# Order of work in units without an edge tile, waits on the first tile's rows, and one load semaphore in layer B

**Profile.** One profiled execution on the slowest core, in us unless ns is written; L12 is line 12 of the kernel. 1 busy time (PEld: TensorE's weight loads), 2 busy tenths in 40 slices (PEclk: granted clock), 3 DMA queues, 4 the chain that ended last, 5 costly groups with the idle time before them and its releaser, 6 DMA issues.

```text
span 1380.2 us, 31832 instructions
## 1 busy us (share of the span) xinstructions
PE 1245.5 (90%) x7663; PEld 993.2 (72%) x7663; DVE 1067.9 (77%) x3953; ACT 963.4 (70%) x2060; POOL 918.2 (67%) x942
## 2 busy tenths in 40 slices
PE   2899999999869999999994799999999999999982
PEld 1788777777658777777773477777777777777761
DVE  4566666666539999999997178888888888888876
ACT  0344444444427777777776469999999999999986
POOL 3777777777477777777776777776666666666100
PEclk9999999999989999999997899999999999999986
DMA  3898988989678888888884456776767776667531
GB/s 96 264 296 280 282 276 277 287 282 280 200 229 243 279 272 272 262 272 268 274 272 155 147 182 204 216 217 210 214 210 215 213 213 211 213 213 214 164 118 74
DMA packets 196948, 312.73 MB, mean 227 GB/s; under 512 B 33662, under 2 KB 68972, under 8 KB 196898
## 3 DMA queue, kind: packets, MB, share of 16 engines
q1 hardware_dynamic: 166642, 250.15, 54.1%
q0 software_dynamic: 30112, 61.84, 18.2%
q10 hardware_dynamic: 144, 0.20, 0.1%
HBM read 209.61 MB, written 102.45 MB: 226 GB/s over the span
## 4 chain that ended last, share of the span: by engine, by line
PE 56%; DMA 12%; issue 11%; DVE 10%; POOL 7%; ACT 3%; DVEq 1%; SPq 0%; POOLq 0%; ACTq 0%
POOL xsrc L1177 7%; PE bank L909 6%; PE bank L971 6%; PE bank L982 6%; DMA xsrc<-in_x,index 6%; PE bank L957 6%; DMA xsrc<-h,index 4%; PE bank L918 4%; PE bank L929 4%; PE bank L994 3%; PE bank L1016 3%; PE bank L1004 3%; PE bank L1007 3%; PE bank L1006 3%; PE bank L951 3%
## 5 line engine op out<-in xcount | busy, mean ns | idle before, releaser
L1177 POOL DMA_INDIRECT xsrc<-h,index x270 | 268.2, 993 | 95.9 <-issue 69.2
L1053 ACT ACTIVATE outt<-ysum,off,rstd 128x128 f32<-128x128 f32 x784 | 322.8, 489 | 3.9 <-DVE off L652 3.9
L1068 ACT ACTIVATE hid<-bank,columns 128x512 f32<-128x512 f32 x196 | 134.7, 687 | 269.8 <-PE bank L918 267.2
L1177 POOL DMA_INDIRECT xsrc<-in_x,index x270 | 256.6, 950 | 89.1 <-issue 65.8
L610 DVE TENSOR_SCALAR sel<-consts,dst_local 128x188 f32<-128x188 f32 (+6 forms) x1026 | 291.4, 311 | 0.2 <-issue 0.2
L909 PE MATMUL bank<-sel,xsrc 128*128 128x188 f32 (+6 forms) x1368 | 227.6, 306 | 51.8 <-DMA xsrc<-h,index 26.9
L929 PEld LDWEIGHTS bank<-weights_all,hid 128*128 128x128 f32 x1568 | 206.9, 192 | 81.8 <-issue 79.0
L1177 POOL DMA_INDIRECT esrc<-x,tile_index x196 | 186.4, 951 | 101.7 <-issue 54.0
L909 PEld LDWEIGHTS bank<-sel,xsrc 128*128 128x128 f32 x1368 | 205.2, 192 | 61.5 <-issue 45.8
L1177 POOL DMA_INDIRECT edst<-x,tile_index x196 | 201.0, 1026 | 63.6 <-issue 58.8
L617 DVE BATCH_NORM_STATS2 stats<-ysum 128x6 f32<-128x256 f32 x588 | 222.6, 420 | 3.4
(11 more groups left out here) (125 smaller groups left out, 1989.5 us busy)
## 6 DMA issues: line engine op xcount, KB each, us to landing
xin<-in_node_tiles SPq DMA_DIRECT2D x98, 256.0 KB, 4.6
xin<-h SPq DMA_DIRECT2D x98, 256.0 KB, 3.1
xres<-in_x SPq DMA_DIRECT2D x98, 256.0 KB, 3.5
xin<-x SPq DMA_DIRECT2D x98, 256.0 KB, 3.2
h<-outt SPq DMA_DIRECT2D x97, 256.0 KB
x<-outt SPq DMA_DIRECT2D x97, 256.0 KB
out_dram<-outt SPq DMA_DIRECT2D x97, 256.0 KB
xsrc<-msgs SPq DMA_DIRECT2D x270, 64.0 KB
```

The source lines that it names most:

```text
L1053: last = a.activation(outt[u % L["outs"]][:, j, :], value[:, j, :], ACT.Identity, bias=ln["off"][:, c:c + 1], scale=ln["rstd"][:, c:c + 1])
L1068: a.activation(hid[s][:], by_j(banks[2 + s]), ACT.Relu, bias=L["b1"][:, 0:1]).then_inc(L["hid"], 1)
L1177: g.indirect_dma_start(dest, None, rows, bass.IndirectOffsetOnAxis(ap=index, axis=0)).then_inc(done, 16)
```

**Old kernel.**

| what | before |
|---|---|
| time, median of 3 runs | 1385.51 us (1384.91 to 1387.3) |
| the profiled execution | 1382.08 us, span 1380.2 us |
| TensorE busy | 1245.5 us (90%) |
| VectorE busy | 1067.9 us (77%) |
| ScalarE busy | 963.4 us (70%) |
| GpSimd busy | 918.2 us (67%) |
| mean granted TensorE clock | 0.975 |

**Task.**

```python
def gin_conv(x, W1, b1, W2, b2):
    agg = segment_sum(x[src], dst, 50000)
    return relu((x + agg) @ W1 + b1) @ W2 + b2
h = relu(gin_conv(x, W1a, ...))                 # layer A
h = relu(gin_conv(h, W1b, ...))                 # layer B
x = layernorm(x + h)
# layer C
gate = sigmoid(x[src] @ Ws + bs + x[dst] @ Wd + bd + attr @ Wa + ba)
msg = gate * (x[src] @ Wm + bm)
agg = segment_sum(msg, dst, 50000)
h = silu(concatenate([x, agg], -1) @ W1 + b1)
x1 = layernorm_affine(x + h @ W2 + b2, gamma, beta)
return layernorm(x + x1)
```

**Change tried.** In units that have no edge tile, ScalarE does the hidden activation of the pair's second group and the copy of the next pair's nodes ahead of the first layer norm; in units with one the order stays. After the last pair, VectorE carries the chain of scales to its end before it goes on to gamma and the residual. The four gathers of the first tile's source rows signal a semaphore each, and TensorE waits for one before each transpose. In layer B the two loads of a group signal one semaphore, and both TensorE and VectorE wait for both loads.

```diff
--- before.py
+++ after.py
@@ -315,8 +315,8 @@
                     "gathered": slot_sems(f"{name}_gathered"), "stored": slot_sems(f"{name}_stored", outs)}
 
         GIN = "index built agg hT mm1 hid mm2 out"
-        A = {**layer_sems("a", GIN + " y"), "x": x, "w1": weights["W1a"], "b1": bias["b1a"], "w2": weights["W2a"], "norm": False, "any": False, "no": 0, "banks": 2, "sels": 2}
-        B = {**layer_sems("b", GIN + " y stats chain normed", outs=BODY), "res": slot_sems("b_res", BODY),
+        A = {**layer_sems("a", GIN + " y"), "x": x, "w1": weights["W1a"], "b1": bias["b1a"], "w2": weights["W2a"], "norm": False, "loads": 1, "any": False, "no": 0, "banks": 2, "sels": 2}
+        B = {**layer_sems("b", GIN + " y stats chain normed", outs=BODY), "loads": 2,
              "x": h1, "w1": weights["W1b"], "b1": bias["b1b"], "w2": weights["W2b"], "b2": brow_bf["b2b"], "norm": True, "any": False, "no": 1, "banks": SLOTS, "sels": 2}
         C = {"name": "c", "outs": SLOTS, **sems("c", "index built edgeT edges logits gatemm half msgT msgmm msg xT xTs sumT aggT w1 hid w2 y "
                                       "stats chain normed wb y2 stats2 out"),
@@ -326,6 +326,7 @@
 
         T = {"stored": slot_sems("t_stored", UNITS), **sems("t", "product copied")}
         TILES_IN = [len(range(s, TILES, UNITS)) for s in range(UNITS)]
+        first_rows = slot_sems("c_first_rows", J)
         A_any, B_any, C_any = ({**L, "any": True} for L in (A, B, C))
         G = sems("any", "filled zero turn index wide across same again repeats keep rows att summed old new scattered")
         s_any = sem("s_any")
@@ -742,7 +743,7 @@
                     scales = Scales(ln_of(ended[1]) if ended else None, pairs_upto(*ended) if ended else 0, L, PAIR, waits, at=0 if odd else FIRST_LINKS)
                     if last := group_at(r, u, 3):
                         lr, lu = last
-                        dve.wait_ge(L["res"][lu], 16 * (lr + 1))
+                        dve.wait_ge(L["in"][lu], 16 * L["loads"] * (lr + 1))
                         dve.wait_ge(L["mm2"], upto(lr, lu))
                         v.scalar_tensor_tensor(ysum[:, lu], by_j(banks[4 + lu % SLOTS]), 0.0, xres[lu][:], ALU.max, ALU.add).then_inc(L["y"], 1)
                     scales.go()
@@ -796,6 +797,8 @@
                     for i in range(2):
                         build(member(after, i), C, scales.go)
                         scales.go()
+                if last and not pair:
+                    scales.end()
                 if scaled:
                     for i in range(2):
                         g = member(scaled, i)
@@ -908,7 +911,7 @@
                             for n, r0, r1, _ in pieces_of(*now):
                                 last = te.matmul(acc[:, :, r0:r1], xsrc[:, ring(u, n), :], sel[u % 2][:, :, r0:r1], start=(r0 == 0), stop=(not L["norm"] and r1 == P))
                         if L["any"] or L["norm"]:
-                            pe.wait_ge(L["in"][u], 16 * (now[0] + 1))
+                            pe.wait_ge(L["in"][u], 16 * L["loads"] * (now[0] + 1))
                         for j in range(J) if L["any"] or L["norm"] else ():
                             last = te.matmul(acc[:, j, :], xin[u][:, j, :], ident, start=L["any"], stop=(L["any"] or j == J - 1), is_transpose=True)
                         last.then_inc(L["agg"], 1)
@@ -985,12 +988,15 @@
                 if tile:
 
                     s = tile[1]
-                    pe.wait_ge(C["gathered"][s], (tile[0] + 1) * (16 * 2 * J))
+
+                    pe.wait_ge(C["gathered"][s], (tile[0] + 1) * (16 * 2 * J) - (16 * J if s == 0 else 0))
                     for rows, b in ((esrc, 0), (edst, 1)):
                         if b == 1 and (not isinstance(r, int) or unit_number(*tile) > 0):
 
                             pe.wait_ge(C["msg"], unit_number(*tile))
                         for j in range(J):
+                            if isinstance(r, int) and unit_number(*tile) + b == 0:
+                                pe.wait_ge(first_rows[j], 16)
                             ins = te.transpose(by_j(banks[b])[:, j, :], rows[s][:, j, :], ident)
                         ins.then_inc(C["edgeT"], 1)
                 if pair:
@@ -1140,12 +1146,16 @@
                     a.activation(gate[:], by_j(banks[3]), ACT.Tanh, bias=half_gate_bias[:, 0:1], scale=0.5)
                     act.wait_ge(C["gatemm"], unit_upto(*tile))
                     a.activation(half_msg[:], by_j(banks[0]), ACT.Identity, bias=half_bm[:, 0:1], scale=0.5).then_inc(C["half"], 1)
-                first_normed(0, range(J))
-                first_normed(1, range(2))
+                if tile:
+                    first_normed(0, range(J))
+                    first_normed(1, range(2))
                 if pair:
                     hidden(member(pair, 1), 1)
                 if after:
                     nodes(member(after, 0), 0)
+                if not tile:
+                    first_normed(0, range(J))
+                    first_normed(1, range(2))
                 first_normed(1, range(2, J))
                 if tile:
                     act.wait_ge(C["msgmm"], unit_upto(*tile))
@@ -1200,7 +1210,8 @@
                 s = tile[1]
                 rows = (esrc, edst)[c]
                 for j in range(J):
-                    by_index(rows[s][:, j, :], nodes, tile_index[s][:, c, j:j + 1], C["gathered"][s])
+                    done = first_rows[j] if isinstance(tile[0], int) and unit_number(*tile) + c == 0 else C["gathered"][s]
+                    by_index(rows[s][:, j, :], nodes, tile_index[s][:, c, j:j + 1], done)
 
             def gather_first_tiles(B, C):
 
@@ -1321,7 +1332,7 @@
                 if number(r, u) >= BODY if isinstance(r, int) else True:
                     sp.wait_ge(B["y"], upto(r, u) - BODY)
                 sp.dma_start(xin[u][:], node_rows(sums if B["any"] else h1, r, u)).then_inc(B["in"][u], 16)
-                sp.dma_start(xres[u][:], node_rows(x, r, u)).then_inc(B["res"][u], 16)
+                sp.dma_start(xres[u][:], node_rows(x, r, u)).then_inc(B["in"][u], 16)
 
             def step_c(C, r, u):
                 regular = not C["any"]
```

**Outcome.** Run time stayed within half a per cent, down by 0.47%.

| what | before | after |
|---|---|---|
| time, median of 5 runs | 1384.91 us (1382.56 to 1387.3) | 1378.55 us (1377.02 to 1379.12) |
| ratio to before, 95% interval | 1 | 0.9953 (0.9938 to 0.9968) |
| span of the profiled execution | 1380.2 us | 1375.2 us |

The change makes the kernel faster by 6.4 us by the medians, and by 4.4 to 8.6 us by the interval of the ratio. The five runs of the kernel before include the three of its page. The page of the kernel after (busy time, share of the span, instructions) shows about the same busy time on every engine as before: VectorE's differs by 0.2 us and TensorE's by 0.4 us.

What follows compares the result with a forecast made beforehand. In the last three units without an edge tile no engine is full; a dependency running round between the engines bounds them. Terms 4.5 + 0.2 + 0.7 = 5.4 us, from 1385.5 to 1380.1 us, range 1377.0 to 1383.6.

Steps and rivals of the forecast that it cites:

- main term: Last three units with nodes but no edge tile: hid first lets TensorE's second layer of group 1 start earlier, 4.5 us together.
- delayed normalizing: Same three units: the normalizing moved behind hid is needed only by the next unit's VectorE, late enough; no loss counted.
- early end of the chain of scales: After the last pair: VectorE's 0.83 us wait for ScalarE goes, but small steps lose their cover; 0.2 us gained.
- first tile's transposes: Start of layer C: three of eight transposes can run before the first tile's last gather lands, 0.7 us gained.
- merged semaphore of layer B: Layer B: TensorE waits for both loads, but its list of waits names no load of layer B; nothing counted.
- rival: Layer B: second load lands late, stopping TensorE 0.4 us for each of 98 groups; costs 39 us, 1419 us; chance 4 in 100.

**Why the prediction was right, and what it left out.**

The time came out inside the predicted range, faster as forecast, and by 6.4 us where 5.4 us were forecast. Term by term:

- The main term was a wait on ScalarE in the last three units that have nodes and no edge tile. There ScalarE applied six pieces of the first layer norm (2.4 us) before the hidden activation that TensorE's second layer of group 1 waits for. The forecast put the waste, from the end of VectorE's sum of group 0 to the start of that second layer, at 4.5 us (1.2, 1.5 and 1.8), and took it to vanish. It was right in its cause and nearly in its size: in the traces this wait fell from 1.16, 1.82 and 1.82 us to 0.15 us each, 4.35 us together. That the sizes agree so closely is in part luck: the middle unit was guessed 0.3 us too low, and 0.45 us of handover that stays was counted as gained. This is the main cause of the measured gain: with ScalarE's new order alone, and nothing else of the change, the kernel ran 4.4 us faster (2.8 to 5.9), and every one of the three waits was down to 0.15 us. With everything but that order, the waits were back at 1.15, 1.81 and 1.83 us. The step that the delayed normalizing comes early enough for the next unit held too: beside the wait and the second layer each unit takes as long as before (8.67 us in the first).
- The step that is missing from the sum is TensorE's clock. The forecast took the second layer of each unit to be as long as before. In the profiled execution of before it ran at a granted clock of 0.50 and 0.54 in the first two of the three units, and in that of after at 0.96 and 1.00; that alone is 1.94 us between these two traces (5.87 us of second layers against 3.93 us). That TensorE's idle waits there cost time through the clock was shown on the old order: with these waits filled by two or three matmuls that nobody reads, the second layers began as late as before and still ran at 1.00, and the kernel gained 1.7 us (0.3 to 2.9). That the new order removes this loss as a rule is not shown: with the order alone, two of the three second layers still ran at 0.57 and 0.64 and took 1.36 us longer than in the changed kernel. In the first unit of the changed kernel it was a matter of timing: the clock fell there too, but only as the second layer ended (0.50 from 1334 to 1336 us), where it cost the unit nothing. How much of the measured 6.4 us is the clock stays open.
- The early end of the chain of scales was put at 0.2 us, as the balance of a wait of 0.83 us and small operations that lose their cover. It was nearly right: from the last sum to the end the kernel takes 22.65 and 22.66 us with it, and 22.90 to 22.95 us in the three traces without it, 0.25 us less.
- The first tile's transposes, three of which can run before the last gather has landed, were put at 0.7 us. From the landing of layer B's last store to the first tile's message matmuls, less what the Wd matmuls took beyond 0.86 us, it is 15.09, 15.06 and 15.10 us in the three traces without the separate waits and 14.50 and 14.48 us in the two with them: 0.6 us. The profiled execution got only 0.12 us of it, as TensorE's clock rose later there (0.69 over the Wd matmuls, against 1.00 before) and these took 1.33 us. That clock moved in the kernels without the change as well (0.86, 0.97 and 1.57 us for these matmuls, against 1.33 and 1.63 us with it), so these traces do not tell whether it takes the gain back as a rule.
- The merged semaphore of layer B, by which TensorE waits for both loads of a group, was put at nothing, with a rival in which the second load comes late and 39 us are lost. From its first to its last sum, layer B takes 345.9 and 346.7 us with one semaphore and 345.7 to 347.1 us with two, and TensorE's list of waits has no load of layer B. The rival falls.

The terms that do not depend on the clock give 4.35 + 0.25 + 0.6 = 5.2 us, within the interval of 4.4 to 8.6 us. What the other three parts add to the order in time is less sure. With everything but ScalarE's order, the kernel was 2.2 us faster than before (1.0 to 3.6), where the last two of these terms allow 0.85 us and the clock of its three second layers gave 0.45 us in its trace; no row shows the rest as an effect of the change. The gains of 6.4 us for the whole and 4.4 us for the order alone come from two rounds in which the kernel before itself differed by 2.6 us (1384.91 and 1382.36 us), and their intervals overlap; by the bare medians the order alone (1377.84 us) would even be the faster of the two.

**What to carry to other kernels.**

Where a steady loop goes into its last steps and part of the work drops out, the order that was tuned for the full step can put an engine's late work ahead of work that another engine waits for; look at each wait there and ask how long its other inputs had been ready. Price such a fix by the distance from the end of the next-latest input to the start of the waiting instruction, not by the whole idle time: TensorE was idle 3.5 us ahead of the last second layer, and 1.7 us could be had. Where TensorE idles for some microseconds between short pieces of work, compare granted clocks before believing a difference of one or two microseconds between two single traces.

**What the runs showed of the hardware.**

The same idle time did not give the same clock. Ahead of the first of the three second layers TensorE's own row shows 2.70 us of idle time with the new order alone and 2.69 us in the changed kernel; the granted clock of the stretch that followed was 0.57 in one and 0.96 in the other. In both the clock fell, only at another point: about 0.3 us into the stretch in one and 1.2 us into it in the other, an estimate from 2.10 us at 0.57 and 1.31 us at 0.96 with levels of 0.5 and 1. With the old order 3.71 us of idle time at the same place were followed by 0.50 in one trace and by 0.70 in another. The lower level is 1.2 GHz (eight matmuls in 1.91 us as recorded), the upper one 2.4 GHz (1.06 us).

The Trainium skill, page "TensorE: Matmul & The Clock Gate", Part 1 (the HAM clock gate), says that the watch on the engine's activity runs free and is not tied to the kernel's start, so the point of change varies. These traces agree, in that the clock fell at another point after the same work and equal idle time.

From the end of VectorE's sum to the start of the waiting matmul 0.14 to 0.15 us passed, in all six cases of the two kernels in which the sum was the last to come.
